# An adaLN-conditioned FFN with a LoRA router: GpSimd's sums moved to VectorE, splits of two chunks at a time, and a lead counted in pairs

## What was changed

- The sums of the weights and the bias additions leave GpSimd and are done on VectorE. The sums are kept as two partial rows (the tile acc), added a pair of chunks at a time, with one more addition at the end of a stage.
- The first 6 chunks are split one by one, all later ones in pairs: one ScalarE instruction and one VectorE instruction for two chunks. From stage 1 on, a pair is also loaded with one transfer, into 3 raw pairs in place of 6 raw chunks. The u tiles are split for two batches at a time.
- ScalarE and VectorE no longer follow the ring of 16: the table AHEAD says for each pair that TensorE works on how many pairs ahead they have gone before they turn to the other work of that point (1 to 3 in stage 1, 3 to 5 in stage 2, 5 to 7 in stage 3).
- The 32 products of the kernel mixing go to ScalarE, and VectorE sums them in five additions. They borrow the space of res, whose loads therefore wait for the split mixing matrix.
- The spreading of stage 0's sums moves to chunk 1 of stage 1, the low products from chunk 6 to 4, the transposes from 10 to 9, stage 0's outputs from 12-15 to 11-14. LoRA's B, bias and res are loaded from other points. The first weights are loaded by ScalarE's queue, VectorE rounds the first x chunk, and there are 6 warm-up matmuls in place of 8.

```diff
+SINGLES = 6
+PAIRS = CHUNKS // 2
+NP = NW // 2
 RING = CHUNKS
 WRAW = 6
+WPAIRS = WRAW // 2
 XRAW = 4
 LORA_PIECES = DOUT // BANK
-NX = CHUNKS + LORA_PIECES
...
+def unit(g):
+    return g if g < SINGLES else (SINGLES + g) // 2
+def chunks_of(u):
+    return (u, u + 1) if u < SINGLES else (2 * u - SINGLES, 2 * u - SINGLES + 2)
...
-DVE_SUMS = 2
...
+AHEAD = [None, [1, 1, 1, 2, 2, 2, 3, 3], [3, 3, 3, 4, 4, 5, 5, 5], [5, 5, 6, 6, 6, 7, 7, 7]]
+LORA_AFTER, BIAS_AFTER = 11, 12
+RES_AFTER = [13, 15, 22, 29, 39]
...
+SPREAD0_AT, LOW_AT, HWT_AT, MIX0_AT = 1, 4, 9, [11, 12, 13, 14]
+MIX_AT = [2, 3, 4, 5]
+SPREAD_AT = 14
...
+        def w_item(u):
+            c0, c1 = chunks_of(u)
+            k, w = c1 - c0, WIDTH[c0 // CHUNKS]
+            raw, slot = c0 % WRAW, c0 % RING
+            return w_raw[:, raw:raw + k, 0:w], w_hi[:, slot:slot + k, 0:w], w_lo[:, slot:slot + k, 0:w]
...
+        def upto(t):
+            n, j = t // PAIRS, t % PAIRS
+            return t + AHEAD[n][j] if n < LAST else NP - 1
...
+            def load_pair(i):
+                sp.wait_ge(w_split, unit(2 * (i - WPAIRS)) + 1)
+                sp.wait_ge(wsum_added, sums_of(i - WPAIRS))
+                n, c = i // PAIRS, 2 * i % CHUNKS
+                sp.dma_start(pair_raw(i), w_tiles[n][c:c + 2, :, :].rearrange("c p n -> p c n"))\
+                  .then_inc(w_pair_in[i % WPAIRS], 16)
...
             def load_res(n):
-                if n >= 2:
+                if n < 2:
+                    sp.wait_ge(mix_split, 1)
+                else:
                     sp.wait_ge(stored[n % 2], n // 2 * BATCH * 16)
...
-            def add_bias(n):
-                if n == 0:
-                    pool.wait_ge(bias_in, 16)
-                pool.wait_ge(res_in[n % 2], (n // 2 + 1) * 16)
-                for b in range(BATCH):
-                    rows = res[:, n % 2, b, 0:NOUT[n]]
-                    nc.gpsimd.tensor_tensor(out=rows, in0=rows, in1=bias_bc[:, BASE[n]:BASE[n] + NOUT[n]], op=ALU.add)\
-                      .then_inc(res_biased, 1)
-            for g in range(DVE_SUMS * CHUNKS, NW):
-                n, c = g // CHUNKS, g % CHUNKS
-                pool.wait_ge(w_raw_in[g % WRAW], (g // WRAW + 1) * 16)
-                if c >= 1:
-                    total = wsum[:, n % 2, 0:WIDTH[n]]
-                    if c == 1:
-                        pool.wait_ge(wsum_split, n - 1)
-                    pool.wait_ge(wsum_added, n * (CHUNKS - 1) + c - 1)
-                    nc.gpsimd.tensor_tensor(out=total, in0=w_item(g - 1)[0] if c == 1 else total, in1=w_item(g)[0],
-                                            op=ALU.add).then_inc(wsum_added, 1)
-                if g in BIAS_AT:
-                    add_bias(BIAS_AT[g])
-            add_bias(LAST)
...
+            def products(k):
+                if k == 0:
+                    act.wait_ge(soft_step, 7)
+                    act.wait_ge(kern_in, 16)
+                for b in range(BATCH):
+                    nc.scalar.activation(product(k)[:, b * CH:(b + 1) * CH], kern[:, k, :], ACT.Copy,
+                                         scale=att_bc[:, b * KERN + k:b * KERN + k + 1]).then_inc(prod_done, 1)
...
+            act.dma_start(w_raw[:, 0, 0:WIDTH[0]], w_tiles[0][0, :, :]).then_inc(w_raw_in[0], 16)
...
+                hi_w(u)
+            for k in range(KERN // 2):
+                products(k)
+            hi_w(U0)
+            for k in range(KERN // 2, KERN):
+                products(k)
+            i = PAIRS
+            for t in range(PAIRS, LAST * PAIRS):
+                n, j = t // PAIRS, t % PAIRS
+                while i < upto(t):
+                    i += 1
+                    hi_w(unit(2 * i))
+                    if i % PAIRS == 0:
+                        hi_wsum(i // PAIRS - 1)
+                if j == 0:
+                    if n == 1:
...
+            def add_pair(i):
...
+                n, j = i // PAIRS, i % PAIRS
+                if j == 0:
                     return
...
+                total = acc[:, :, 0:WIDTH[n]]
+                if j >= 2:
+                    dve.wait_ge(wsum_added, sums_of(i - 1))
+                elif n >= 1:
+                    dve.wait_ge(wsum_split, n)
+                nc.vector.tensor_tensor(out=total, in0=pair_raw(i - 1) if j == 1 else total, in1=pair_raw(i), op=ALU.add)\
...
+                dve.wait_ge(prod_done, KERN * BATCH)
+                nc.vector.tensor_tensor(out=flat[:, 0:3 * size], in0=flat[:, 0:3 * size], in1=flat[:, 3 * size:6 * size], op=ALU.add)\
+                  .then_inc(mix_step, 1)
+                nc.vector.tensor_tensor(out=total, in0=total, in1=product(PROD_HOME), op=ALU.add).then_inc(mix_step, 1)
+                dve.wait_ge(mix_step, 2)
...
+            def add_bias(n):
+                if n == 0:
+                    dve.wait_ge(bias_in, 16)
+                dve.wait_ge(res_in[n % 2], (n // 2 + 1) * 16)
+                rows = res[:, n % 2 * BATCH:(n % 2 + 1) * BATCH, 0:NOUT[n]]
+                cols = bias_bc[:, BASE[n]:BASE[n] + NOUT[n]].unsqueeze(1).broadcast_to([P, BATCH, NOUT[n]])
+                nc.vector.tensor_tensor(out=rows, in0=rows, in1=cols, op=ALU.add).then_inc(res_biased, 1)
...
+            att_copies()
+            lo_w(U0)
+            lo_wsum(0)
+            i = PAIRS
+            for t in range(PAIRS, LAST * PAIRS):
+                n, j = t // PAIRS, t % PAIRS
+                while i < upto(t):
+                    i += 1
+                    lo_w(unit(2 * i))
+                    if i % PAIRS == 0:
+                        lo_wsum(i // PAIRS - 1)
+                    add_pair(i)
+                if j == 0:
+                    if n == 1:
+                        sum_kernels()
+                    lo_u(n - 1, 0)
+                    lo_u(n - 1, 2)
+                if j == 0 and n >= 2:
+                    add_agg(n - 1)
+                if t == PAIRS + LOW_AT // 2:
                     route()
-                if n == 1 and c == HWT_AT - BEHIND:
-                    for b in range(BATCH):
-                        dve.wait_ge(hwt_hi_done, b + 1)
-                        minus(hwt_lo[:, b, :], ps[:, 0, b, 0:P], hwt_hi[:, b, :]).then_inc(hwt_split, 1)
-                mix_at = [at - BEHIND for at in MIX0_AT] if n == 1 else MIX_AT
-                if n >= 1 and c == mix_at[0] - 1:
-                    add_agg(n - 1)
-                for b in range(BATCH):
-                    if n >= 1 and c == mix_at[b]:
+                if t == PAIRS + 3:
+                    lo_x(U0)
+                    lo_x(U0 + 1)
+                if t == PAIRS + HWT_AT // 2:
+                    dve.wait_ge(hwt_hi_done, 1)
+                    minus(hwt_lo[:, :, :], ps[:, 0, :, 0:P], hwt_hi[:, :, :]).then_inc(hwt_split, 1)
```

More of the change, by code:

```diff
@@ L52 @@
 CP_END = CP_B0 + 2
[L56 to L59, removed]
-DVE_SUMS = 2
[L64 to L80, removed]
+PE_HIDDEN1, PE_HIDDEN2, PE_LOGITS, PE_TRANSPOSE, PE_SPREAD = 1, 3, 5, 9, 11
+ACT_GELU1, ACT_GELU2, ACT_EXP = 3, 5, 8
+DVE_MAX, DVE_NORM, DVE_DIAGONAL = 7, 8, 9
+PROD_HOME = 6
+AHEAD = [None, [1, 1, 1, 2, 2, 2, 3, 3], [3, 3, 3, 4, 4, 5, 5, 5], [5, 5, 6, 6, 6, 7, 7, 7]]
+LORA_AFTER, BIAS_AFTER = 11, 12
+RES_AFTER = [13, 15, 22, 29, 39]
+WARM_UP = 6
+SPREAD0_AT, LOW_AT, HWT_AT, MIX0_AT = 1, 4, 9, [11, 12, 13, 14]
+MIX_AT = [2, 3, 4, 5]
+SPREAD_AT = 14
 LAST_MIX_AT = {(0, 4): 0, (0, 7): 1, (0, 10): 2, (0, 13): 3}
@@ L113, in build @@
         w_raw = sb("w_raw", [P, WRAW, WMAX])
-        res = sb("res", [P, 2, BATCH, WMAX])
+        res = sb("res", [P, 2 * BATCH, WMAX])
         bias_bc = sb("bias_bc", [P, DOUT])
-        wsum = sb("wsum", [P, 2, WMAX])
+        acc = sb("acc", [P, 2, WMAX])
         wsum_bc = sb("wsum_bc", [P, 2, WMAX])
@@ L145, in build @@
         w_raw_in = [sem(f"w_raw_in{s}") for s in range(WRAW)]
+        w_pair_in = [sem(f"w_pair_in{s}") for s in range(WPAIRS)]
+        x_first = sem("x_first")
         x_hi_done = sem("x_hi_done")
@@ L195, in pieces, with sums_of, x_item, pair_raw @@
             return [(0, half), (half, NOUT[n])] if (n, b) == (LAST, BATCH - 1) else [(0, NOUT[n])]
[L197 to L211, removed]
+        def sums_of(i):
+            return i // PAIRS * PAIRS + max(i % PAIRS, 1)
+        def x_item(u):
+            c0, c1 = chunks_of(u)
+            raw = x_raw[:, c0 % XRAW:c0 % XRAW + c1 - c0, :]
+            if c0 < CHUNKS:
+                return raw, x_hi[:, c0:c1, :], x_lo[:, c0:c1, :]
+            return raw, b_hi[:, c0 - CHUNKS:c1 - CHUNKS, :], b_lo[:, c0 - CHUNKS:c1 - CHUNKS, :]
+        def w_item(u):
+            c0, c1 = chunks_of(u)
+            k, w = c1 - c0, WIDTH[c0 // CHUNKS]
+            raw, slot = c0 % WRAW, c0 % RING
+            return w_raw[:, raw:raw + k, 0:w], w_hi[:, slot:slot + k, 0:w], w_lo[:, slot:slot + k, 0:w]
+        def pair_raw(i):
+            w, raw = WIDTH[i // PAIRS], 2 * i % WRAW
+            return w_raw[:, raw:raw + 2, 0:w]
+        def product(k):
+            flat = res[:, :, :].rearrange("p a w -> p (a w)")
```

(147 more changed lines are left out.)

178 lines of the change are left out of this document (86 added, 92 removed).

## What the kernel has to compute

```python
# x: (32, 128, 2048), cond_128: (32, 128)
h = gelu(cond_128 @ W0 + b0); h = gelu(h @ W1 + b1)
att = softmax(h @ W2 + b2)                        # (32, 8)
agg_w = einsum('bk,koi->boi', att, weight)        # (32, 128, 128)
agg_b = att @ bias_k                              # (32, 128)
y = einsum('boi,bih->boh', agg_w, x) + agg_b[:, :, None]
weights = sparsemax(y @ W_router.T + b_router)    # (32, 128, 8)
h = einsum('bsd,edr->bser', y, lora_A)
out = x + y @ W_base.T + b_base + einsum('bser,bse,ero->bso', h, weights, lora_B)
```

## The kernel as it stood

| | before |
|---|---|
| time, median of 3 (lowest to highest) | 249.68 us (248.98 to 249.9) |
| span of the profiled execution | 245.9 us |
| spans of the 8 cores | 240.4 to 246.0 us |
| mean granted TensorE clock, 8 cores | 0.973 to 0.994 |
| TensorE busy | 228.6 us (93%) |
| VectorE busy | 150.4 us (61%) |
| ScalarE busy | 75.2 us (31%) |
| GpSimd busy | 74.8 us (30%) |
| chain that ended last: TensorE, VectorE, DMA | 60%, 22%, 9% |

### One profiled run, no edit

The page is one execution under the profiler, slowest core; times in us unless marked ns, Lnnn a source line. Parts: engine busy times, 40 slices in busy tenths (PEclk is TensorE's granted clock), DMA queues, the critical chain, the costliest instruction groups (busy, mean ns, idle before and its releaser), DMA issues.

```text
span 245.9 us, 3168 instructions; the slowest of 8 cores (240.4 to 246.0 us)
## 1 busy us (share of the span) xinstructions
PE 228.6 (93%) x1125; PEld 212.8 (87%) x1125; DVE 150.4 (61%) x265; ACT 75.2 (31%) x140; POOL 74.8 (30%) x80
## 2 busy tenths in 40 slices
PE   7999999999992659999999999999999999999991
PEld 5898989999991549999999999999999999999980
DVE  3588899999969999483957437833334652400002
ACT  4493965351144322140313225111313401000000
POOL 1000000000058995300899834285455000000000
PEclk9999999999999597999999999999999999999997
DMA  6989985468993123428664563345450011100001
GB/s 163 272 237 288 306 253 154 111 196 235 261 276 133 36 73 98 113 75 297 174 195 118 139 208 78 83 134 144 86 208 0 0 73 73 39 0 36 3 36 36
DMA packets 20679, 33.45 MB, mean 136 GB/s; under 512 B 2224, under 2 KB 17848, under 8 KB 20536
## 3 DMA queue, kind: packets, MB, share of 16 engines
q1 hardware_dynamic: 18936, 30.84, 43.4%
q10 hardware_dynamic: 1728, 2.41, 2.7%
HBM read 29.05 MB, written 4.19 MB: 135 GB/s over the span
## 4 chain that ended last, share of the span: by engine, by line
PE 60%; DVE 22%; DMA 9%; ACT 3%; issue 2%; SPq 1%; DVEq 0%
PE ps L589 20%; PE ps L591 20%; PE ps L590 20%; DVE w_lo L384 6%; DVE wsum L404 4%; DMA x_raw<-in_lora_b 3%; DMA x_raw<-in_x_t 3%; DVE mix L460 3%; DMA w_raw<-in_w_tiles 3%; DVE x_lo L384 2%; DVE b_lo L384 1%; DVE wts L506 1%; DVE u_lo L384 1%; ACT x_hi L300 1%; SPq L226 1%
## 5 line engine op out<-in xcount | busy, mean ns | idle before, releaser
L589 PE MATMUL ps<-w_hi,x_hi 128*128 128x436 f32 (+1 forms) x316 | 116.2, 368 | 0.3 <-DVE w_lo L384 0.3
L590 PE MATMUL ps<-w_lo,x_hi 128*128 128x436 f32 (+1 forms) x316 | 114.9, 364 | 0.0
L591 PE MATMUL ps<-w_hi,x_lo 128*128 128x436 f32 (+1 forms) x316 | 114.9, 364 | 0.0
L384 DVE TENSOR_TENSOR w_lo<-w_raw,w_hi 128x436 fp32r<-128x436 f32 (+1 forms) x80 | 64.1, 807 | 44.6 <-ACT w_hi L300 44.5
L300 ACT ACTIVATE w_hi<-w_raw 128x436 fp32r<-128x436 f32 (+1 forms) x80 | 45.3, 570 | 101.7 <-PE ps L591 62.3
L589 PEld LDWEIGHTS ps<-w_hi,x_hi 128*128 128x128 f32 x316 | 60.3, 191 | 4.0 <-DVE w_lo L384 0.5
L591 PEld LDWEIGHTS ps<-w_hi,x_lo 128*128 128x128 f32 x316 | 60.2, 191 | 3.6
L590 PEld LDWEIGHTS ps<-w_lo,x_hi 128*128 128x128 f32 x316 | 60.4, 191 | 3.3
L290 POOL TENSOR_TENSOR wsum<-wsum,w_raw 128x436 f32<-128x436 f32 x42 | 48.5, 1155 | 27.5 <-DMA w_raw<-in_w_tiles 25.2
L290 POOL TENSOR_TENSOR wsum<-w_raw 128x436 f32<-128x436 f32 x3 | 2.9, 960 | 85.1 <-DMA w_raw<-in_w_tiles 85.1
L528 DVE TENSOR_TENSOR res<-ps,res 128x436 f32<-128x436 f32 (+3 forms) x21 | 11.6, 558 | 21.3 <-PE ps L591 20.8
(11 more groups left out here) (86 smaller groups left out, 118.2 us busy)
## 6 DMA issues: line engine op xcount, KB each, us to landing
w_raw<-in_w_tiles SPq DMA_DIRECT2D x48, 218.0 KB, 3.2
w_raw<-in_w_tiles SPq DMA_DIRECT2D x32, 219.0 KB, 5.0
x_raw<-in_x_t SPq DMA_DIRECT2D x16, 256.0 KB, 5.9
res<-in_x_rows SPq DMA_DIRECT2D x3, 872.0 KB, 6.0
out<-res SPq DMA_DIRECT2D x7, 218.0 KB, 2.4
bias_bc<-in_b_base SPq DMA_DIRECT2D x1, 1024.0 KB, 6.5
x_raw<-in_lora_b SPq DMA_DIRECT2D x4, 256.0 KB, 7.6
res<-in_x_rows SPq DMA_DIRECT2D x1, 876.0 KB, 8.2
```

What stands on the lines that cost most here:

```text
L384: return nc.vector.tensor_tensor(out=out, in0=a, in1=hi.bitcast(F32), op=ALU.subtract)
L589: mm(dst, a_hi, m_hi, start=start, stop=False)
L590: mm(dst, a_hi, m_lo, start=False, stop=False)
L591: return mm(dst, a_lo, m_hi, start=False, stop=stop)
```

## On the chip

Run time went up by 0.85%.

The changed kernel took 251.66 us (median of 4, 251.23 to 252.19) beside 249.5 us for the kernel before on the same chip: 1.0085 times as long, 95% interval 1.0051 to 1.0118. It is 0.85% slower. Its profiled execution has a span of 249.4 us (8 cores, 245.9 to 249.4) and took 251.23 us.

A forecast was written before the change was run, and what follows sets the result against it. TensorE was taken to bound the kernel nearly everywhere. From 249.7 us, less 9.0 of idle, 3.5 of low clock and 0.5 at the start, plus 1.5 of new waits, came 238.2 us, range 234.5 to 244.

The forecast's parts named there:

- The old stall goes: Router chain, 72 to 92 us: TensorE's 9.0 us of idle go as GpSimd's additions leave and the chain gets five chunks.
- VectorE's sums are paid for: VectorE: added sums and biases lie outside the path, against savings from slowing, pairs and mixing; a pair costs about 1.07 us.
- 24 and 9 us more, 16, 7 and 4 us less: VectorE: gains 24 us of sums and 9 of biases; loses 16 of slowing, 7 through pairs, 4 of kernel mixing.
- 4 us of kernel mixing, which ScalarE takes: VectorE's load: some 4 us of kernel mixing leave it and go to ScalarE.
- The first chunk may start 0.5 us sooner: Start of the kernel: the first chunk may start earlier, 0.5 us taken off the time.
- 1.5 us for new short waits: First stage, where inputs arrive late: new short waits around the pairs add 1.5 us to the time.
- The 9.0 us of idle go: TensorE between 72 and 92 us: all 9.0 us of idle time are taken off the time.
- 3.5 us of clock: Low granted clock between 72 and 92 us: costs at most 5.0 us, of which 3.5 us are taken off.
- The way to a slower kernel: Pairs double load-to-split delay; TensorE could stall 2 us in six places, clock falls, about 253 us; slower: chance 0.07.

## Afterwards

### Why the prediction was wrong

**What was predicted.** 238.2 us, faster by 4.6%, mainly because a stall of TensorE at the router would go. The measured time is 251.66 us, 0.85% slower. The main cause is that the change put the mixing of the 8 kernels into ScalarE's order as one block of 32 products, and five sums behind it on VectorE, all ahead of the split of u that TensorE needs at the start of stage 1 to spread the column sums. TensorE stood 9.0 us there (57.4 to 66.4 us), and the granted clock fell to 0.50, the 1.2 GHz level. With seven of the eight kernels left out of the mixing the stall was gone and the time was 240.9 us; with the mixing alone put back on VectorE it was 244.4 us.

**The old stall goes: right.** The step said that TensorE's 9.0 us of idle time between 72 and 92 us, mostly a wait for the router's result, would go with GpSimd's work and with more chunks between the low products and the transposes. TensorE was busy for 20.00 of those 20.00 us afterwards, at clock 1.00. The router chain on VectorE took 4.4 us (76.6 to 81.0 us) in place of 9.4 us (73.0 to 82.4 us). GpSimd's slowing is visible in single instructions, as in the addition of the router bias, before and after:

```profile
74.18 1.03 DVE L487 TENSOR_TENSOR low<-low,brt_bc 128x32 f32<-128x32 f32 x1
...
77.94 0.19 DVE L552 TENSOR_TENSOR low<-low,brt_bc 128x32 f32<-128x32 f32 x1
```

The first of them ended at 75.21 us, and the additions that GpSimd did beside it at 75.15 us. These rows agree with the Trainium skill, SBUF — State Buffer, section Terms, which says that VectorE and GpSimd take one pair of ports by an exclusive lock for a whole instruction. How much of the gain came from GpSimd's silence and how much from the longer lead was not separated.

**VectorE's sums are paid for: right.** Pairs were estimated at 1.07 us for 876 columns and took 1.06 to 1.07 us. VectorE was busy for 147.3 us in place of 150.4 us, in spite of the sums and biases that it took over. The terms of this step (24 and 9 us more, 16, 7 and 4 us less) would have made it 6 us more, so the savings were larger than estimated; which of them is not separated.

**"4 us of kernel mixing, which ScalarE takes": the step that failed.** The prediction counted the mixing as load taken off VectorE and gave it no price and no place on ScalarE. In the trace of the changed kernel one product takes 388 ns, and 16 in a row take 4.79 us, so the block of 32 with one split of a pair in it ran from 45.5 to 55.8 us. VectorE, which was to be relieved, idled 5.7 and 4.9 us meanwhile, for splits that ScalarE could not do. Then VectorE needed 5.6 us more for the sums and the mixing's own split before it came to u_lo. The Trainium skill, ScalarE: Activation LUTs, section What ACT_TABLE_LOAD costs, gives about 280 ns + 0.833 ns per element for an ACTIVATE with one pointer operand, and an overlap of about 93 ns back to back: 387 ns for 128 columns and 294 ns from one to the next, an estimate. The trace agrees, with 388 ns and, from the 16 in 4.79 us, 293 ns. With the mixing on VectorE, 16 multiply-adds took 4.29 us there, mostly in time that was free.

**"The first chunk may start 0.5 us sooner", "1.5 us for new short waits": mis-sized.** On core 0, the slowest, TensorE's idle time in the first 45 us grew from 2.9 to 6.7 us, by 3.8 us where the two terms together gave 1.0 us; over the eight cores the mean grew by 2.0 us. On core 0 the first x chunk and the first weights, the latter loaded through ScalarE's queue, were there only at 6.2 and 6.4 us, so that TensorE waited for 3.0 us, and later it starved for 2.1 us. After that first wait, moreover, its matmuls came every 0.37 us until 12.7 us and every 0.20 us from then on (438 columns each, so the 1.2 GHz level, although the profile's granted clock reads 1.00 there). Over the eight cores the fast pace began at 8.1 to 12.8 us, and in the kernel before at about 5 to 10.8 us. By 45 us core 0 had 25 fewer matmuls on record than before (warm-up not counted), which is 5.0 us at 0.20 us each. Whether the two warm-up matmuls that were taken out have a part in it is not shown, as no run put them back. With the first stage put back alone (single splits, the attention's steps at their old points, the first load in its old queue) the time was 249.2 us, 0.9999 of the kernel before, though up to 1.0 us of that gain is a shorter stall before the spreading. Moving the two gelus one unit later did not change the time (251.4 us). So the mixing block cancelled the gain, and the first stage made the sum come out slower. Which of its parts did so is open.

**"The 9.0 us of idle go" and 3.5 us of clock, as a term of the sum: somewhat too high.** They were read on core 0, whose wait for the router was 7.0 us; over the eight cores it was 1.5 to 7.2 us. With both causes put back the kernel took 0.9675 of the time before, 8.1 us less, with up to 1.5 us of stall still left before the spreading, where the sum had 12.5 us for these two terms and 11.5 us in all.

**The way to a slower kernel** was given as pairs that double the delay from load to split, for about 253 us. The time came near that, but by another way, so the nearness is luck: the pairs' part, if any, is inside the 0.9% of the first stage, and the later stages, which are pairs throughout, have no wait of TensorE between 110 and 230 us.

### What to carry to other kernels

When work moves to an engine with free time, look for the instructions that then stand behind it in that engine's order, and count from the timeline when the block starts, how long it runs and who needs the next thing: ScalarE had 70% of its time free and still made everybody wait, because 10 us of products stood almost in one piece ahead of the splits that VectorE needed. A change that removes one stall can make another as long, so follow the new order of every engine for one stage past each barrier, not only for the wait that the change is to remove. Read a wait on all cores before it becomes a term of the sum.

### What the runs showed of the hardware

- A stall is paid twice, and not in proportion. With the mixing back on VectorE, waits of 1.6 to 2.8 us before the spreading left the granted clock from 45 to 72 us at 1.00 on five cores, and waits of 2.4 to 2.8 us took it to 0.94 on three. Two cores that both waited 2.8 us did 127 matmuls in that window at 1.00 and 119 at 0.94. The stall of 9.0 us took it to 0.81.
- Beside GpSimd, VectorE instructions of two very different sizes took up to 0.8 to 0.9 us more each, so small ones suffer most in proportion: 1.03 us for 128x32 elements that take 0.19 us alone, and up to 1.54 us for a w_lo of 436 columns, where 438 columns took 604 ns alone. From 110 to 150 us such a w_lo took 916 ns on average, against 1066 ns for two such chunks in one instruction once GpSimd is silent.
